# K projected ahead of the turned x, V in two parts around the early scores, the first pairs turned ahead of the mask products

**Trace summary.** The page is one execution under the profiler, slowest core; times in us unless marked ns, Lnnn a source line. Parts: engine busy times, 40 slices in busy tenths (PEclk is TensorE's granted clock), DMA queues, the critical chain, the costliest instruction groups (busy, mean ns, idle before and its releaser), DMA issues.

```text
span 35.3 us, 757 instructions; the slowest of 8 cores (34.1 to 35.3 us)
## 1 busy us (share of the span) xinstructions
PE 30.8 (87%) x268; PEld 23.3 (66%) x268; DVE 21.9 (62%) x73; ACT 16.2 (46%) x49; POOL 7.8 (22%) x29
## 2 busy tenths in 40 slices
PE   0999949989969999899999989999999999999300
PEld 1333056969435455495678669999999999999100
DVE  0000533495999999994780362488898988984300
ACT  0096000450599999999993003890068426000000
POOL 3894060000398779200000005300000000000000
DMA  0039926579989999975000000000000000000020
GB/s 0 0 96 340 207 49 159 187 260 372 356 345 395 296 345 336 326 296 196 30 0 0 0 0 0 0 0 9 0 0 0 0 19 0 0 0 0 0 57 17
DMA packets 1587, 4.14 MB, mean 117 GB/s; under 512 B 176, under 2 KB 1200, under 8 KB 1200
## 3 DMA queue, kind: packets, MB, share of 16 engines
q1 hardware_dynamic: 1296, 3.77, 33.6%
q10 hardware_dynamic: 288, 0.33, 2.6%
HBM read 4.03 MB, written 0.07 MB: 116 GB/s over the span
## 4 chain that ended last, share of the span: by engine, by line
PE 54%; DVE 18%; ACT 10%; DMA 9%; issue 2%; DVEq 0%
PE ps L356 10%; PE ps L402 10%; PE ps L366 10%; DMA x_sb<-in_x 9%; ACT prob L432 8%; DVE minus_masked L504 8%; PE ps L252 4%; PE ps L240 4%; DVE minus_top L512 3%; PE ps L258 3%; PE ps L280 2%; DVE probT L518 2%; PE ps L349 1%; ACT probT L438 1%; PE ps L278 1%
## 5 line engine op out<-in xcount | busy, mean ns | idle before, releaser
L252 PE MATMUL ps<-ident,prob 128*128 128x128 f32 x32 | 5.3, 287 | 0.6 <-ACT prob L428 0.3
L270 PE MATMUL ps<-const-bfloat16-1.0 128*32 128x512 bf16 x11 | 4.7, 561 | 0.8 <-PEq L648 0.8
L252 PEld LDWEIGHTS ps<-ident,prob 128*128 128x128 f32 x32 | 3.3, 140 | 3.0 <-ACT prob L428 1.8
L428 ACT ACTIVATE prob<-minus_masked,minus_top 128x256 f32<-128x256 f32 x8 | 4.0, 494 | 1.4 <-DVE minus_top L504 1.4
L356 PE MATMUL ps<-x1cT,wu_sb 128*128 128x128 f32 x32 | 4.1, 278 | 0.0
L366 PE MATMUL ps<-x2T,wg_sb 128*128 128x128 f32 x32 | 4.1, 275 | 0.0
L464 ACT ACTIVATE gate<-ps 128x512 f32<-128x512 f32 x4 | 2.4, 598 | 3.5 <-PE ps L366 3.5
L356 PEld LDWEIGHTS ps<-x1cT,wu_sb 128*128 128x128 f32 x32 | 3.8, 192 | 0.0
L366 PEld LDWEIGHTS ps<-x2T,wg_sb 128*128 128x128 f32 x32 | 3.8, 192 | 0.0
L402 PE MATMUL ps<-wd_sb,hid 128*128 128x128 f32 x32 | 3.8, 276 | 0.0
L432 ACT ACTIVATE prob<-ps,minus_top 128x256 f32<-128x256 f32 x8 | 3.7, 476 | 0.1
(11 more groups left out here) (107 smaller groups left out, 44.0 us busy)
## 6 DMA issues: line engine op xcount, KB each, us to landing
wu_sb<-in_wuT SPq DMA_DIRECT2D x1, 1088.0 KB, 9.4
wg_sb<-in_wgT SPq DMA_DIRECT2D x1, 1088.0 KB, 11.8
wd_sb<-in_wdT SPq DMA_DIRECT2D x1, 1088.0 KB, 13.9
k_in<-in_kpack ACTq DMA_DIRECT2D x1, 192.0 KB, 3.4
mask_sb<-in_mask ACTq DMA_DIRECT2D x1, 128.0 KB, 3.8
o_in<-in_opack SPq DMA_DIRECT2D x1, 80.0 KB, 3.9
row_sb<-in_rows SPq DMA_DIRECT2D x1, 80.0 KB, 6.7
q_in<-in_qpack SPq DMA_DIRECT2D x1, 66.0 KB, 3.5
```

What stands on the lines that cost most here:

```text
L252: last = nc.tensor.transpose(t_place(j, i)[:, c, :], prob[:, j, i, c * P:(c + 1) * P], ident[:, :])
L270: nc.tensor.matmul(ps[0:ROWS, bank, :], ones[:, 0:ROWS], ones, start=True, stop=True, skip_group_check=True)
L428: nc.scalar.activation(prob[:, j, i, :], minus_masked[:, j, i, :], ACT.Exp, scale=-1.0, bias=minus_top[:, j, i:i + 1], accum_out=z[:, h:h ...
```

**Old kernel.**

| what | us |
|---|---|
| median of 3 runs (lowest, highest) | 36.87 (36.66, 36.89) |
| the profiled execution, its own time | 37.01 |
| its span on the slowest core (all cores 34.1 to 35.3) | 35.3 |
| TensorE busy | 30.8 (87%) |
| VectorE busy | 21.9 (62%) |
| ScalarE busy | 16.2 (46%) |
| first loads (x on SyncE's queue, k_in on ScalarE's) issued at | 0.79 |
| x landed, VectorE starts at | 3.83 |

**Computes.**

```python
xn = _layernorm(x)
Q, K, V = split_heads(xn @ w_q.T), split_heads(ctx @ w_k.T), split_heads(ctx @ w_v.T)
scores = einsum('bhqd,bhkd->bhqk', Q, K) / sqrt(8)
scores = where(mask[:, None] == 0, -1e9, scores)
x = x + (softmax(scores) @ V) @ w_o.T + b_o
x = x + ffn(_layernorm(x))          # routing, 32 experts, one shared expert
```

**Modification.** One warming product fewer runs. K's product is issued before the turn of x. V's product is cut in two: the half of the first 128 context rows runs behind Q, into bank 5, and the other behind the early scores, into bank 6; each half has its own copy, and the late scores wait for both. The first pair of heads is turned before the mask products of banks 4 and 5, the second before those of 6 and 7; one warming product between the turns goes. wv changes places with the mask: it is second in ScalarE's queue, and the mask third in SyncE's.

```diff
-WARM = 8
+WARM = 7
+V_BANK = (5, 6)
 def _(sp):
     sp.dma_start(x_sb[:, :], x).then_inc(d_x, 16)
     sp.dma_start(q_in[:, :], qpack).then_inc(d_q, 16)
-    sp.dma_start(wv_sb[:, :], wvT).then_inc(d_wv, 16)
+    sp.dma_start(mask_sb[:, :], mask).then_inc(d_mask, 16)
...
+    def project_values(c):
+        nc.tensor.matmul(ps[:, V_BANK[c], 0:P], ctxT[:, c * P:(c + 1) * P], wv,
+                         start=True, stop=True).then_inc(v_ps, 1)
...
     keep_awake(WARM, 0)
+    pe.wait_ge(d_k, 16)
+    nc.tensor.matmul(ps[:, 4, 0:S], wk, ctxT, start=True, stop=True).then_inc(k_ps, 1)
     pe.wait_ge(ident_ready, 1)
     pe.wait_ge(xc_ready, 1)
     nc.tensor.transpose(ps[:, 5, 0:P], xc[:, :], ident[:, :]).then_inc(xcT_ps, 1)
-    pe.wait_ge(d_k, 16)
-    nc.tensor.matmul(ps[:, 4, 0:S], wk, ctxT, start=True, stop=True).then_inc(k_ps, 1)
...
     pe.wait_ge(d_wv, 16)
-    for c in range(KC):
-        last = nc.tensor.matmul(ps[:, 5, c * P:(c + 1) * P], ctxT[:, c * P:(c + 1) * P], wv,
-                                start=True, stop=True)
-    last.then_inc(v_ps, 1)
+    project_values(0)
...
     pe.wait_ge(rstdT_ready, 1)
-    pe.wait_ge(v_ready, 1)
+    project_values(1)
+    pe.wait_ge(v_ready, KC)
     pe.wait_ge(q_ready, 4)
     for s in (2, 3):
         for r in range(RG):
             head_scores(r, s, start=(s == 2))
+    turn(0)
     pe.wait_ge(bias_ready, 1)
     for b in (4, 5):
         last = mask_bank(b)
     last.then_inc(late_ready, 1)
-    turn(0)
+    turn(1)
     for b in (6, 7):
         last = mask_bank(b)
     last.then_inc(late_ready, 1)
-    for j in (1, 2):
-        turn(j)
-        pe.wait_ge(top_ready, 2 * (j + 2))
-        keep_awake(1, j + 1)
+    turn(2)
+    pe.wait_ge(top_ready, 8)
+    keep_awake(1, 3)
     turn(3)
...
 def _(act):
     act.dma_start(k_in[:, :], kpack).then_inc(d_k, 16)
-    act.dma_start(mask_sb[:, :], mask).then_inc(d_mask, 16)
+    act.dma_start(wv_sb[:, :], wvT).then_inc(d_wv, 16)
...
-    act.wait_ge(v_ps, 1)
     act.wait_ge(pool_set, 1)
     for c in range(KC):
-        last = nc.scalar.activation(
+        act.wait_ge(v_ps, c + 1)
+        nc.scalar.activation(
             v_wide[:, c, :, :].rearrange("k r (s x) -> k r s x", s=SL)[:, :, :, 0:DK],
-            ps[:, 5, c * P:(c + 1) * P].rearrange("k (r s d) -> k r s d", r=RG, s=SL), ACT.Copy)
-    last.then_inc(v_ready, 1)
+            ps[:, V_BANK[c], 0:P].rearrange("k (r s d) -> k r s d", r=RG, s=SL), ACT.Copy).then_inc(v_ready, 1)
```

**Estimate beforehand.** Up to the first mask maximum one chain was taken to bound the kernel: x lands, is centred, turned, projected to Q, placed, multiplied by K. 0.5 less 0.0 to 0.1 gave 0.4 to 0.5 us gained: 36.43 us, range 36.1 to 36.95.

**After the run.** The edit cost 10.3% of the run time.

The changed kernel takes 40.52 us (median of 6 runs, 40.44 to 40.72) against 36.83 (36.59 to 36.92): a ratio of 1.103, 95% interval 1.0997 to 1.1071.

What follows compares the result with a forecast made beforehand.

Steps and rivals of the forecast that it cites:

- The scores keep their 1.24 us: Early scores on TensorE, behind placing Q: duration stays 1.24 us, so the first mask maximum starts near 8.2 instead of 8.70.
- The strongest way to slower: TensorE's pace rises later: late scores end near 11 instead of 9.5, VectorE stalls 0.6, time 37.4; slower by over 1%: 0.11.
- K can run ahead and the turn of x starts 0.2 us later: Ahead of Q: K runs from 4.2 to near 5.05; placing Q starts near 6.45 instead of 6.96, 0.5 us earlier.
- The wait for V's second copy: Late scores wait for it, starting about 8.8, no earlier than before; first exponential perhaps 0.1 us later than it could be.

**Why the prediction was wrong.**

A gain of 0.4 us was forecast (36.43), and the change cost 3.7 (40.52). The main cause: with the changed order TensorE stays at its 1.2 GHz level, or falls back to it, through scores, turns and mask products on some of the cores, and the slowest core sets the time. Spans over 36 us stand on one to five of the eight cores in each of six executions, of which one was traced; the kernel before had 34.1 to 35.3 in its trace. In the trace of the kernel after, the five slow cores did the sixteen early score instructions in 2.0 to 2.1 us where fast cores take 1.15, and the slowest kept that pace until about 16.5 us; it ended 4.3 us behind a core of the same execution that had x at the same time and ran them at the fast pace. With a warming product put as a filler into each of TensorE's three new or lengthened waits (ahead of Q, behind the first half of V, and ahead of the late scores), and nothing else changed, the time was 37.10 us, beside 37.04 for the kernel before.

- **"The scores keep their 1.24 us": the step that failed.** The duration was taken from a core whose TensorE had just reached 2.4 GHz, and carried into an order with one warming product less, half of V taken away from ahead of the scores, and waits ahead of Q and of the scores. On the slowest core of the kernel after it was 2.09. The step shows most plainly on a core whose x came when it did on the core that the prediction read (3.84 and 3.83): placing Q began at 6.27, ahead of the 6.45 forecast, then the scores took 2.02, and the first maximum came at 8.85 instead of 8.2. In its sum the prediction counted the missing warming product only as a TensorE that is free earlier (the seven end at 3.95), and the moved half of V only as one more wait for a copy; the pace that both help to hold stood only in its way to slower.
- **The strongest way to slower was the right mechanism at the wrong size.** It said that the pace might rise later, and put that at 37.4, with late scores that end near 11 and a first turned pair that stalls VectorE by 0.6. On the slowest core the late scores ended at 12.51, and the half pace reached through two rounds of mask products and into the third turned pair: its lag behind the fast core was 1.55 us at the first mask maximum, 2.81 at the first turn, 3.27 at the first late exponential and 4.32 at the end. A chance of 0.11 for slower was too low for a way that was seen. (The 9.5 given there for late scores at the fast pace does not fit the prediction's own start of 8.8: with 1.24 for sixteen they end near 10.0; on a fast core they ended at 9.70.)
- **"K can run ahead and the turn of x starts 0.2 us later", so that placing Q starts 0.5 earlier.** The 0.5 was read on the core whose x came last (3.83), and that core did K at half pace (1.06 us): its first maximum came 4.87 us after x, while on two cores of the same execution with x at 3.58 and 3.74, and K in 0.60, it came after 4.22 and 4.17. So a part of what K seemed to cost there was pace. Where x came late the step held: with x at 4.00 a fast core of the kernel after had its first maximum 4.33 later, and 8.2 less 3.83, the forecast, is 4.37. Where x comes early, K in front makes the turn wait. On the slowest core of the kernel after K was at work from 3.90, the centred x was ready at about 4.2, and its turn ended at 5.35, behind K's 1.15 us. Two pairs of cores show the price: with x at 3.31 and K at the fast pace on both, placing Q began at 5.75 with K behind the turn and at 5.88 with K ahead of it (in the changed kernel with eight warming products); with x at 3.25 and 3.23 and K at half pace on both, at 6.26 in the kernel before and at 6.46 in the kernel after.
- **The wait for V's second copy** was foreseen with the late scores at about 8.8; at the fast pace they began at 8.55. Its second cost was not: it parts the early scores from the late ones while the pace is still low (0.37 us of idle ahead of the late ones on the slowest core). With both V products ahead of the scores four of eight cores still lost the early pace, but it returned within the scores, and the time was 38.18 instead of 40.52; that run also has more work ahead of the scores, so what the wait alone costs was not shown.
- **No one part is the whole cause.** With the warming product put back alone the median stayed at 40.97; with the turn of x put back alone it was 38.69; in the kernel before, taking away the warming product alone gave 37.89. Each thins or parts TensorE's work of the first 10 us, and with each the number of cores that lose the pace, or the time for which they lose it, was another.
- **Even with the pace kept no gain was seen**: 37.10 with the three fillers beside 37.04, and with the turn of x put back ahead of K the three executions without a slow core took 36.63 to 36.86, the one of the changed kernel with eight warming products 37.02, beside 36.83. The forecast gain of 0.4 to 0.5 did not exist on the cores where x is early, and the fillers cost time of their own: on cores with K at half pace Q started at 6.02 with a filler ahead of it and at 5.81 without.

The Trainium skill, page "TensorE: Matmul & The Clock Gate", section "What's actually happening", says of this clock that "the default state is throttled, and activity releases the throttle." The traces agree as to the two levels: every core begins slow (seven products of 512 columns in 2.95 to 3.15 us, two mask products of that width later in 0.59), and the sixteen scores take 2.09 or 1.15. They agree as to the release in that fillers, which only add activity, brought the pace back. They differ in that activity was not always enough: on the slowest core of the kernel after TensorE was busy 6.08 of 6.10 us from 10.4 to 16.5, and its products took the durations of 1.2 GHz until about the end of it.

What stays open: which of the three fillers is needed, and why one core of an execution loses the pace and another does not, even behind the same wait of 0.43 us ahead of the scores. The kernel before, too, took 37.8 to 38.5 us in 5 of 27 runs beside these experiments; no trace of such a run of it was taken, so that this is the same loss was not shown.

**What to carry to other kernels.**

In a kernel of tens of microseconds, work that TensorE does while it waits is part of the design: before a product is moved or a warming product dropped, look at what is left ahead of the first stage that needs the pace, on all cores, and price that stage at half pace as well. When a product is pulled ahead of one that waits for data, compare with the core whose data comes earliest, too. A result near 10% with fast and slow cores in one execution asks for a comparison of two cores stage by stage before anything is undone.

**What the runs showed of the hardware.**

- Near-continuous work does not always bring the fast level: on core 4 of the kernel after TensorE was busy 2.07 of 2.10 us from 7.2 to 9.3 and 2.08 of 2.10 from 10.4 to 12.5 with score products, and stayed at half pace; it rose only in the turns and mask products behind them, at about 16.5, with no gap from 12.5 on.
- The fast level can be lost again: core 0 of the kernel after was fast from the last warming products on (seven in 2.96 us) and fell at about 6.8, to rise again at about 13.6.
- The granted clock in the profile read 1.00 on core 4 through 12 us in which products took the durations of 1.2 GHz. Where the level fell within the trace the column showed it: 0.53 and 0.50 on core 0, and the same on one core of the run with a filler ahead of the late scores alone.
- A small change of the early work turns single cores, and the time need not follow: the changed kernel had spans over 36 us on 0 to 2 cores of an execution with eight warming products and on 1 to 5 with seven, and the times were 40.97 and 40.52.
